# Self-attention in halves of two heads, with keys projected first and the output projection among the last halves

## The edit

- The scores of a group are made in two halves of two heads. The key tile has no zeros any more: each head takes its own 64 rows of queries and keys, so that the product of one head lies in rows 0 to 63 and that of the other in rows 64 to 127. Each head writes a score bank of its own; there are two sets of two banks.
- VectorE takes each half's maxima, negated, in two instructions; the scaling moves into ScalarE's copy of the queries. Exponentials, divisions, turning and copies go by halves, and the turned probabilities of a half are copied in one instruction of 768 columns.
- The key chunk is projected first in each token tile, and its weights are loaded first. The first two score halves are issued before the last two query chunks are turned.
- The output projection of a pair of groups is issued among the last halves, into a score bank; the last pair's comes at the end.

```diff
-    G_UNITS = 3
+    N_HALVES = N_HEADS // 2
     N_GROUPS = N_KV
-    N_UNITS = G_UNITS * N_GROUPS
+    HEADS_H = 2
+    ORDER = (Q_CHUNKS, *range(Q_CHUNKS), N_CHUNKS - 1)
     N_QK = QT * QK_CHUNKS
     N_PROJ = QT * N_CHUNKS
-    T_FILLS = QT * (Q_CHUNKS + 2)
-    TR_FILLS = T_FILLS + N_UNITS
+    Q_FILLS = Q_CHUNKS + 2
+    T_FILLS = QT * Q_FILLS
     N_PAIR = N_GROUPS // 2
-    LAG_COPY = 2
+    LAG = 4
+    PROB_SLOTS = 6
     KEYS = P + 2 * P
+    SPANS = ((0, P), (P, KEYS))
+    STEPS = N_HALVES + LAG
...
-        qT = sb("qT", [P, N_HEADS // 2, T])
-        kT = sb("kT", [P, N_KV, 2, T])
+        qT = sb("qT", [P, N_HALVES, T])
+        kT = sb("kT", [P, N_KV, T])
...
-        probs = sb("probs", [P, 3, Q_MULT, KEYS])
-        probsT = sb("probsT", [P, 2, G_UNITS, CHUNK])
+        probs = sb("probs", [P, PROB_SLOTS, HEADS_H, KEYS])
+        probsT = sb("probsT", [P, 3, 3, CHUNK])
...
         proj = [psum(f"proj{i}", [P, CHUNK]) for i in range(2)]
-        turn = [psum(f"turn{i}", [P, CHUNK]) for i in range(3)]
-        score = [psum(f"score{i}", [P, CHUNK]) for i in range(G_UNITS)]
+        turn = psum("turn", [P, 2, CHUNK])
+        score = psum("score", [P, 2, HEADS_H, CHUNK])
+        out_sum = score[:, 0, :, 0:D]
...
+
+        def fills_through(i):
+
+            return i // QK_CHUNKS * Q_FILLS + i % QK_CHUNKS + 2
...
                 def turn_qk(i):
-                    q, c = i // QK_CHUNKS, i % QK_CHUNKS
+                    q, c = i // QK_CHUNKS, ORDER[i % QK_CHUNKS]
                     pe.wait_ge(roped_ready, at(b, N_QK, i + 1))
-                    for part in range(1 if c < Q_CHUNKS else 2):
-                        f = q * (Q_CHUNKS + 2) + c + part
-                        claim_turn(f)
+                    for part in range(2 if c == Q_CHUNKS else 1):
+                        f = fills_through(i) - 1 - (c == Q_CHUNKS) + part
+                        if f < 2:
+                            pe.wait_ge(probs_copied, at(b, N_HALVES, 0))
+                        else:
+                            pe.wait_ge(turn_copied, at(b, T_FILLS, f - 1))
                         for n in range(4):
-                            if c < Q_CHUNKS:
+                            if c == Q_CHUNKS:
+                                piece = k_twice[:, q, part * 4 + n, :, :].rearrange("p s d -> p (s d)")
+                            else:
                                 piece = roped[:, i % 3, n * P:(n + 1) * P]
-                            else:
-                                piece = k_twice[:, q, part * 4 + n, :, :].rearrange("p s d -> p (s d)")
-                            mm = nc.tensor.transpose(turn[f % 3][:, n * P:(n + 1) * P], piece, keep.ident[:, :])
+                            mm = nc.tensor.transpose(turn[:, f % 2, n * P:(n + 1) * P], piece, keep.ident[:, :])
                         mm.then_inc(turn_done, 1)
+                def scores(h):
+
+                    g, held = h // 2, h % 2
+                    pe.wait_ge(turn_copied, at(b, T_FILLS, Q_FILLS + 3 + h // 4))
+                    if h == 0:
+                        pe.wait_ge(z_ready, at(b, QT, 0))
+                    pe.wait_ge(exp_done, at(b, N_HALVES, max(h - 1, 0)))
+                    for side in range(HEADS_H):
+                        nc.tensor.matmul(score[:, held, side, 0:KEYS], ident_bf[:, :], masks_bf[:, :], start=True, stop=False)
+                    for q, (lo, hi) in enumerate(SPANS):
+                        for side in range(HEADS_H):
+                            r = slice(side * DH, (side + 1) * DH)
+                            mm = nc.tensor.matmul(score[:, held, side, lo:hi], qT[r, h, q * P:(q + 1) * P],
+                                                  kT[r, g, 0:hi - lo], start=False, stop=(q == 1))
+                    mm.then_inc(score_done, 1)
+
+                def turn_probs(h):
+
+                    pe.wait_ge(normed, at(b, N_HALVES, h + 1))
+                    if h == 0:
+                        pe.wait_ge(turn_copied, at(b, T_FILLS, T_FILLS))
+                    pe.wait_ge(probs_copied, at(b, N_HALVES, h))
+                    for side in range(HEADS_H):
+                        for u in range(3):
+                            mm = nc.tensor.transpose(turn[:, side, u * P:(u + 1) * P],
+                                                     probs[:, h % PROB_SLOTS, side, u * P:(u + 1) * P], keep.ident[:, :])
+                    mm.then_inc(probs_turned, 1)
+
+                def weigh_values(pair):
+
+                    pe.wait_ge(probs_copied, at(b, N_HALVES, 4 * (pair + 1)))
+                    if pair:
+                        pe.wait_ge(oT_copied, at(b, N_GROUPS, 2 * pair))
+                    for u, (bank, tile, first) in enumerate(((0, 0, True), (1, 0, True), (1, 1, False))):
+                        for s in range(2):
+                            mm = nc.tensor.matmul(proj[bank][s * DH:(s + 1) * DH, :], v[:, tile, 2 * pair + s, :],
+                                                  probsT[:, (2 * pair + s) % 3, u, :], start=first, stop=(u != 1))
+                    mm.then_inc(pv_done, 1)
+
+                def project_out(pair, q):
+
+                    if pair == 0 and q == 0:
+                        pe.wait_ge(w_out_in, 16)
+                        pe.wait_ge(exp_done, at(b, N_HALVES, N_HALVES - 1))
+                    pe.wait_ge(oT_copied, at(b, N_GROUPS, 2 * (pair + 1)))
+                    for m in range(Q_MULT):
+                        mm = nc.tensor.matmul(out_sum[:, q, :], oT[:, pair, m, q * P:(q + 1) * P], w_out[:, pair, m, :],
+                                              start=(pair == 0 and m == 0), stop=(pair == N_PAIR - 1 and m == Q_MULT - 1))
+                    if pair == N_PAIR - 1:
+                        mm.then_inc(out_done, 1)
                 pe.wait_ge(xT_in, b * 16 + 16)
                 for q in range(QT):
-                    for c in range(N_CHUNKS):
-                        j = q * N_CHUNKS + c
+                    for pos, c in enumerate(ORDER):
+                        j = q * N_CHUNKS + pos
                         if j >= 2:
                             pe.wait_ge(y_ready, at(b, N_PROJ, j - 1))
                         else:
-                            pe.wait_ge(z_ready, at(b, QT, 0))
+                            pe.wait_ge(oT_copied, at(b, N_GROUPS, 0))
                         pe.wait_ge(w_qkv_in[c // 2], 2 * 16)
                         for k in range(KT):
                             mm = nc.tensor.matmul(proj[j % 2][:, :], xT[:, k, q * P:(q + 1) * P],
                                                   w_qkv[:, k, c * CHUNK:(c + 1) * CHUNK],
                                                   start=(k == 0), stop=(k == KT - 1))
                         mm.then_inc(proj_done, 1)
-                        i = q * QK_CHUNKS + c
-                        if c < QK_CHUNKS and i >= 2:
+                        i = q * QK_CHUNKS + pos
+                        if pos < QK_CHUNKS and i >= 2:
                             turn_qk(i - 2)
+
+                pe.wait_ge(consts_cast, 2)
+                scores(0)
                 turn_qk(N_QK - 2)
+                scores(1)
                 turn_qk(N_QK - 1)
...
+                for step in range(2, STEPS):
+                    if step < N_HALVES:
+                        scores(step)
+                    h = step - LAG
+                    if h >= 4 and h % 4 == 0:
+                        weigh_values(h // 4 - 1)
+                    if h >= 0:
+                        turn_probs(h)
+                    if step in (N_HALVES, N_HALVES + 1):
+                        for q in range(QT):
+                            project_out(step - N_HALVES, q)
+                project_out(2, 0)
                 weigh_values(N_PAIR - 1)
-
-
-                pe.wait_ge(w_out_in, 16)
-                pe.wait_ge(oT_copied, at(b, N_GROUPS, N_GROUPS))
+                project_out(2, 1)
                 for q in range(QT):
-                    for k in range(N_PAIR * Q_MULT):
-                        mm = nc.tensor.matmul(proj[q][:, 0:D], oT[:, k // Q_MULT, k % Q_MULT, q * P:(q + 1) * P],
-                                              w_out[:, k // Q_MULT, k % Q_MULT, :],
-                                              start=(k == 0), stop=(k == N_PAIR * Q_MULT - 1))
-                    mm.then_inc(out_done, 1)
+                    project_out(N_PAIR - 1, q)
...
                 for q in range(QT):
-                    for c in range(N_CHUNKS):
-                        j = q * N_CHUNKS + c
+                    for pos, c in enumerate(ORDER):
+                        j, i = q * N_CHUNKS + pos, q * QK_CHUNKS + pos
                         dve.wait_ge(proj_done, at(b, N_PROJ, j + 1))
-                        if c < QK_CHUNKS:
+                        if pos < QK_CHUNKS:
...
                             nc.vector.tensor_tensor(v[:, q, :, :], proj[j % 2][:, :].rearrange("p (h d) -> p h d", d=DH),
```

(141 more changed lines are left out.)

45 lines of the change are left out of this document (3 added, 42 removed).

## What the kernel has to compute

```python
def _L0_attn_ref(x, qkv_w, qkv_b, out_w, out_b, sinks):
    # 32 query heads of 64, 8 key/value heads, window 128, causal
    qkv = x @ qkv_w.T + qkv_b
    ...
    q = _apply_rope(q, ...)
    k = _apply_rope(k, ...)
    logits = jnp.einsum('bqhmd,bkhd->bhmqk', q, k) * SM_SCALE
    ...
    w = e / (jnp.sum(e, axis=-1, keepdims=True) + exp_sink)
    out = jnp.einsum('bhmqk,bkhd->bqhmd', w, v).reshape(Bv, Tv, N_HEADS * HEAD_DIM)
    return out @ out_w.T + out_b
...
x = _layernorm(x + _L0_attn_ref(x, ...), axis=-1)
```

## Baseline

| before | us |
|---|---|
| median of 3 runs (lowest, highest) | 1398.8 (1393.97, 1405.03) |
| the profiled execution: time, span | 1408.18, 1406.4 |
| busy in the span: TensorE, VectorE, ScalarE, GpSimd | 1231.0, 956.7, 653.3, 436.2 |
| score products L277, busy in all four batches | 106.8 |
| mask products L273 | 39.5 |
| probabilities turned L288; values weighed L299 | 49.2; 51.5 |
| output projection L320 | 56.2 |
| maxima L384; copies of probabilities L410 (VectorE) | 66.1; 59.8 |
| exponentials L521 (ScalarE); divisions L472 (GpSimd) | 103.7; 92.5 |

### One profiled run, no edit

The page is one execution under the profiler, slowest core; times in us unless marked ns, Lnnn a source line. Parts: engine busy times, 40 slices in busy tenths (PEclk is TensorE's granted clock), DMA queues, the critical chain, the costliest instruction groups (busy, mean ns, idle before and its releaser), DMA issues. The chain is left out here.

```text
span 1406.4 us, 24468 instructions
## 1 busy us (share of the span) xinstructions
PE 1231.0 (88%) x7660; PEld 778.1 (55%) x7660; DVE 956.7 (68%) x1904; ACT 653.3 (46%) x1553; POOL 436.2 (31%) x526
## 2 busy tenths in 40 slices
PE   7889899898897598989799879999897699999996
PEld 3445455455455473456445654466343588888884
DVE  6765774774782487868675968767782567767776
ACT  2541450550460275668366846666565233333331
POOL 4444443452551370025100620044000034343432
PEclk9899899899898699999899999999998699999999
DMA  8000000000000001000100010000000333233320
GB/s 308 16 1 0 15 0 0 15 0 0 0 0 24 20 2 48 2 2 2 49 1 2 2 49 2 1 1 1 1 2 0 107 103 125 105 105 109 121 98 30
DMA packets 19531, 51.65 MB, mean 37 GB/s; under 512 B 3629, under 2 KB 7597, under 8 KB 19311
## 3 DMA queue, kind: packets, MB, share of 16 engines
q1 hardware_dynamic: 15965, 39.49, 8.2%
q10 hardware_dynamic: 3474, 11.00, 2.1%
HBM read 49.16 MB, written 1.32 MB: 36 GB/s over the span
## 5 line engine op out<-in xcount | busy, mean ns | idle before, releaser
L1422 ACT ACTIVATE probs<-xscore 128x512 f32<-128x512 f32 (+1 forms) x416 | 225.2, 593 | 117.9 <-PE xscore L895 115.9
L1145 DVE TENSOR_REDUCE mx_part<-wide 128x1 f32<-128x448 f32 x352 | 198.1, 619 | 22.2 <-PE wide L862 21.3
L1609 PE MATMUL gate_up<-h_parts,w_parts 128*128 128x512 f32 x792 | 195.8, 397 | 3.8 <-DVE w_parts L1659 3.8
L1609 PEld LDWEIGHTS gate_up<-h_parts,w_parts 128*128 128x128 f32 x792 | 151.6, 192 | 38.3 <-issue 4.2
L1766 POOL TENSOR_TENSOR act_w<-prod,mix_w 128x512 f32<-128x512 f32 x66 | 107.3, 1626 | 191.9 <-DVE prod L1718 162.8
L895 PE MATMUL xscore<-qTx,kTx 128*128 128x256 bf16 (+1 forms) x832 | 138.0, 283 | 23.8 <-DVE qTx L1170 13.5
L915 PE MATMUL outs<-probs,v 128*32 128x256 f32 (+2 forms) x1792 | 144.4, 397 | 0.1
L521 ACT ACTIVATE probs<-score,negm 128x128 f32<-128x128 f32 (+1 forms) x256 | 103.7, 427 | 61.8 <-DVE negm L388 61.8
L472 POOL TENSOR_TENSOR probs<-probs,rden 128x512 f32<-128x512 f32 x64 | 92.5, 1466 | 127.8 <-DVE rden L402 127.8
L895 PEld LDWEIGHTS xscore<-qTx,kTx 128*128 128x128 bf16 (+1 forms) x832 | 63.7, 100 | 121.9 <-ACT probs L1422 81.5
L1802 ACT ACTIVATE th<-gate_up 128x512 f32<-128x512 f32 x66 | 39.5, 598 | 173.7 <-PE gate_up L1609 173.7
(11 more groups left out here) (179 smaller groups left out, 2030.6 us busy)
## 6 DMA issues: line engine op xcount, KB each, us to landing
mix_w<-mix_rows SPq DMA_DIRECT2D x33, 512.0 KB, 3.9
weights<-in_pairs SPq DMA_DIRECT2D x33, 384.0 KB, 4.1
ctxT<-in_ctxT SPq DMA_DIRECT2D x3, 1601.0 KB, 6.8
w_qkv<-in_qkv_wT ACTq DMA_DIRECT2D x3, 1024.0 KB, 9.9
w_out<-in_out_wT ACTq DMA_DIRECT2D x1, 2048.0 KB, 20.3
ctxT<-in_ctxT ACTq DMA_DIRECT2D x1, 1601.0 KB, 21.9
b_qkv<-in_qkv_b ACTq DMA_DIRECT2D x3, 512.0 KB, 10.9
xT<-in_xT SPq DMA_DIRECT2D x4, 256.0 KB, 2.8
```

What stands on the lines that cost most here:

```text
L1145: nc.vector.tensor_reduce(mx_part[:, q, e, c - 1:c] if c else mx[:, q, e, 0:1], max_bank(g, i)[:, 0:cols], AX_X, ALU.max).then_inc(mx_read ...
L1422: nc.scalar.activation(probs[0:n, m % 6, :, :].rearrange("p e t -> p (e t)"), score[pair][0:n, :], ACT.Exp).then_inc(exp_done, 1)
L1609: mm = nc.tensor.matmul(gate_up[:, c, s, :], w_parts[:, slot, w, lo:lo + P], h_parts[:, h, k, c * HALF:(c + 1) * HALF], start=(i == 0), st ...
```

## Timing with the edit

Change in run time: -2.8%.

The changed kernel takes 1364.38 us (median of 4 runs, 1362.15 to 1366.9) against 1401.91 us for the kernel before on the same chip (4 runs, 1393.97 to 1407.5). The ratio is 0.9719, 95% interval 0.9684 to 0.9754: 37.5 us faster, where 90 us were forecast. The profiled execution has a span of 1361.5 us, 44.9 us less than that of before. Most of the difference, 40.8 us of it, lies in the self-attention: its last output product ends at 447.1 us before and at 406.3 us after. From first score to first score the first three passes gain 11.5, 11.2 and 10.2 us.

A forecast was written before the change was run, and what follows sets the result against it. TensorE was taken to bound scores and output projection, VectorE the projections, nothing the drain. Savings of 10.5, 6 and 6 us made 22.5 us a batch, 90 for four: 1399 - 90 = 1309 us; predicted 1310, range 1285 to 1345.

The forecast's parts named there:

- Output projection: End of each batch pass: three of four pairs' products move among the last halves, about 3.5 us stay exposed, 10.5 us saved.
- TensorE has room among the last halves: Drain before the output projection: nothing is the limit there, so TensorE can take three of four pairs' output products.
- Score loop: Scores of eight groups: a group falls from 6.0 to 5.2 us, saving 6 us a batch.
- the two 64-row tiles run side by side: Score products: two 64-row tiles writing separate banks overlap, leaving TensorE about 4.7 us a group; if not, about 1335 us.
- TensorE at 4.7 us a group: Score loop: TensorE's work per group once the two 64-row tiles run side by side, about 4.7 us.
- VectorE, put at 4.6 us a group: Score loop: VectorE loses three scalings but still needs about 4.6 us a group for maxima and copies.
- Keys first: Start of each pass: scores start before the last two query chunks are turned, saving about 6 us a batch.

## Looking back

### Why the prediction was wrong

The direction held; the size did not. The forecast was 22.5 us a pass over one batch, 90 us in all; measured were 11.2 us in the second pass of the trace and 37.5 us in the timed runs. In that pass, drain and output projection gained 5.2 us where 10.5 us were forecast, the scores lost 0.4 us where a gain of 6 us was forecast, and the projections gained 6.4 us where 6 us were forecast.

**Main cause.** TensorE stays the limit of the score loop, and the forecast counted 10.5 us of its work that was only moved as time saved, into a stretch where it had 4.6 us of idle time. A pass shorter by 22.5 us would last 86.5 us; the changed kernel keeps TensorE busy for 85.87 us of a pass, so the forecast could come true only with 0.6 us of idle time. In a pass its busy time fell by 10.0 us (95.90 to 85.87 us), its idle time by only 1.1 us (13.1 to 12.0 us), because the change opened new gaps while it filled old ones: in the scores TensorE's idle time rose from 1.1 to 5.9 us. With only the keys put back last it was still 4.6 us; what in the chain of halves makes it was not isolated. A further gap lies in the drain, the stretch after the last score products, up to the last weighing of values, and the moved products hide it. A half, the scores of two heads, now fills both turning banks, so it is turned, copied by VectorE, and only then the next is turned, 2.0 us a half. With the output projection put back at the end, the drain took 18.4 us (16.6 us in the kernel before) and the kernel 24 us more than the change. With a second turning set in that drain, and the projection still at the end, the drain took 12.7 us and the kernel 0.973 of the time before, against 0.972 for the change: moving the projection does hardly more than repair what the single turning set costs.

**Output projection, 10.5 us a pass forecast.** The step that TensorE has room among the last halves for three of the four pairs' products failed, not the idea of hiding them. In the kernel before TensorE was busy 12.0 us of the drain's 16.6 us, so 4.6 us were free for 10.5 us of products; the forecast did not compare the two. It also took the drain from the kernel before, although the change halves the pieces and takes the third turning bank away. With the products of the three pairs left out, the stretch from the last scores to the last product became only 2.5 us shorter (25.9 to 23.4 us), so they are mostly hidden, but in a longer drain. Drain and projection together went from 31.1 to 25.9 us, 5.2 us.

**Score loop, 6 us a pass forecast.** That the two 64-row tiles run side by side was right: with full-row products in the same halves, the products took 1.31 us a half instead of 0.89 us. The size was off. I put TensorE at 4.7 us a group of two halves, by halving the products; it needs 5.35 us, since the products of a half take 0.89 us where halving gives 0.64 us, and the masks 0.42 us where they took the equivalent of 0.32 us. VectorE, put at 4.6 us a group, was busy 8.45 us in those two groups whose time is 11.45 us, 4.2 us a group, and was not the limit: with three quarters of the value products left out, two groups fell from 11.45 to 9.86 us, so TensorE sets the loop. The masks take 0.42 us before 64-row products and 0.33 us before full-row products, and the 64-row products take about 0.2 us more than half of the full-row ones. The Trainium skill, "TensorEngine Tiling (Array Packing)", Key Properties, says that changing the tiling mode drains TensorE. The trace agrees with it so far as the extra time stands where 64-row products meet full-row work; that the drain is the reason is argued, not isolated. Two groups took 11.45 us where they took 11.95 us before, so eight groups gained 2 us, and with only the keys put back last the score stage was 2.1 us shorter than before (42.43 to 40.31 us). In the changed kernel it ended 0.4 us longer (42.87 us).

**Keys first, 6 us a pass forecast.** The projection stage did become 6.4 us shorter (35.41 to 29.03 us); that this figure came out was partly luck, since some of that time only moved. With only the order of the keys put back, the kernel took 9 us more, 2 us a pass, and the second pass in the trace was 4.1 us longer. The forecast ended its sum at the first score, but the early scores then wait in their banks: VectorE starts the first maxima 3.6 us after the first scores began, behind its last two rotations of queries, and TensorE then waits 2.30 us for the exponentials. That the rotations are the whole reason for this wait is argued from the trace. In the kernel with keys last the score stage was 2.6 us shorter.

Put back one at a time, the output projection at the end cost 24 us, full-row products 9 us and keys last 9 us, with an uncertainty of 5 to 9 us each, so that the cost of the full rows is hardly clear of it. The sum, 42 us, lies near the 37.5 us of the whole; no run puts them back together, so that they add up is not shown.

**A term that the sum did not have.** The granted clock. The stages of a pass before ran at 0.94, 0.90, 1.00 and 0.93 of full speed, which by my estimate loses 0.06 x 42.4 + 0.10 x 16.6 + 0.07 x 35.4 = 6.7 us; after, only the scores are below 1.00, at 0.96, which loses 1.7 us. These 5 us, and the score and mask products of eight groups (3 x 1.08 = 3.2 us a group before, 2 x 1.31 = 2.6 us after, so 5 us), make up nearly all of the 10.0 us by which TensorE's busy time fell. By this estimate half of that fall is a help that the forecast did not count, and the gain still fell short of the forecast.

### What to carry to other kernels

Before moving work into a stage, compare it with the idle time of the engine that does it, not with the length of the stage, and work out that stage's length anew with the changed buffers: if a buffer count falls, write down the chain produce, copy, produce again for one set, and compare it with the work to be hidden. A gain counted at the first instruction of the next stage is only real if that stage's slowest resource can start earlier too. When the busiest engine is nearly full, forecast from the change of its own busy time, and count in it what changing between full-row and 64-row work costs, and the time at half clock.

### What the runs showed of the hardware

- Two 64-row float32 tiles into separate banks overlap, but not to a factor of 2: the products of a half took 0.89 us against 1.31 us over full rows, a factor of 1.5, and with the masks 1.31 us against 1.64 us, a factor of 1.25.
- Short gaps cost more than their own length. In the drain with one turning set and the output projection put back at the end, with four gaps of 1.1 to 1.2 us before the last values, the granted clock of TensorE was 0.82, and the same twelve value products took 5.39 us; with a second turning set and gaps of 0.49 and 1.21 us it was 1.00 and they took 2.79 us. The levels are 1.2 and 2.4 GHz. The Trainium skill, "TensorE: Matmul & The Clock Gate", Part 1, says that the clock is set by how busy TensorE has been lately; these drains agree, the one with the longer idle time (6.1 against 3.2 us) has the lower clock.
- Leaving out three quarters of the output products took 7.1 us of TensorE's busy time from the drain and output projection and saved 2.5 us: with these products in the gaps the clock was at 1.00, without them at 0.85.
